# Four-layer graph network: carry between adjacency visits on TensorE, constants in a PSUM bank, and paired half-height products in the first edge stage

### Which function is being tuned?

```python
# layer 0, per edge (tfn = normed x)
wk = relu(edge_features @ k_w1 + k_b1) @ k_w2 + k_b2
wv = relu(edge_features @ v_w1 + v_b1) @ v_w2 + v_b2
k = tensor_product(x_dst, edge_sh, wk, Cqk)      # sum over d, s of x*sh*C, times wk
v = tensor_product(x_dst, edge_sh, wv, Cv)
attn = einsum('ehd,ehd->eh', q[edge_src], k)      # then softmax per segment, weighted sum of v
# layer 2, three times; the kernel uses a dense matrix of edge counts for the sum
agg = segment_sum(h[src], dst, n)
# layer 3, per edge
h1 = concat(x[src], x[dst], edge_attr) @ W1 + b1
h1 = silu((h1 - mean) * rsqrt(var + eps) * gamma + beta)
msgs = h1 @ W2 + b2;  agg = segment_sum(msgs, dst, n)
```

### What was edited?

- Adjacency: VectorE no longer adds the previous block. Each visit's product ends with an f32 product of the identity with the previous visit's block (or with an all-zero slot when the group is new; TensorE reads the slot number into a register), and ScalarE copies the bank into `acc`.
- Layer 0: the second-weight products of keys and values are issued side by side, into two banks. The first edge product is made for two steps at once every second step, into `bH` and `bS`, from one `ef` buffer whose halves hold an odd and an even step; `w1` is held on both halves.
- Layer 3: the scale and shift rows and the ramp of the one-hot are copied once to PSUM bank 4 and read from there.

```diff
...
+                                sp.wait_ge(h_ps.h, h_ps.at(t + 1))
+                                nc.sync.sem_inc(S("sp_turn").h, 1)
+                                sp.dma_start(ef[D - D * par:P - D * par, :], a["ef"][:, bass.ds((t + 2) * SC, SC)]).then_inc(ef_in[par].h, 16)
                                 n = (r + 2) % RING
                                 if known_ge(t, 2):
                                     sp.wait_ge(q_got[par].h, q_got[par].at(i * (16 * CH)))
                                 sp.dma_start(idx[:, n, :], a["idx"][bass.ds(t + 2, 1)].rearrange("t p j -> p (t j)")).then_inc(idx_in[n].h, 16)
                             if known_lt(t, T):
-                                if known_ge(t, 2):
-                                    sp.wait_ge(h_ps.h, h_ps.at(t - 1))
-                                sp.dma_start(ef[D:P, par, :], a["ef"][:, bass.ds(t * SC, SC)]).then_inc(ef_in[par].h, 16)
...
-                        def heads_in(t, par, i):
-
-                            pe.wait_ge(ef_in[par].h, ef_in[par].at((i + 1) * 16))
-                            if known_ge(t, 1):
-                                pe.wait_ge(hid_ok.h, hid_ok.at(t))
-                            nc.tensor.matmul(bH[:], w1[D:P, :], ef[D:P, par, :], start=True, stop=True).then_inc(h_ps.h, 1)
+                        def rows_in(t, par, i):
+
                             pe.wait_ge(x_got[par].h, x_got[par].at((i + 1) * (16 * CH)))
                             if known_ge(t, 1):
                                 pe.wait_ge(z_ok.h, z_ok.at(t))
                             for c in range(CH):
                                 mm = nc.tensor.transpose(bX[:, c * P:(c + 1) * P], gx[:, par, c, :], ident[:])
                             mm.then_inc(xT.h, 1)
+
+                        def hidden_in(t, par, i):
+
+                            odd, even = slice(0, D), slice(D, P)
+                            if known_ge(t, 1):
+                                pe.wait_ge(ef_in[1].h, ef_in[1].at((i + 1) * 16))
+                                pe.wait_ge(hid_ok.h, hid_ok.at(t))
+                                if known_lt(t, T - 1):
+                                    pe.wait_ge(ef_in[0].h, ef_in[0].at((i + 2) * 16))
+                                    if known_ge(t, 2):
+                                        pe.wait_ge(arg_ok.h, arg_ok.at(t - 1))
+                                nc.tensor.matmul(bH[:], w1[odd, :], ef[odd, :], start=True, stop=True).then_inc(h_ps.h, 1)
+                                if known_lt(t, T - 1):
+                                    nc.tensor.matmul(bS[:], w1[even, :], ef[even, :], start=True, stop=True).then_inc(h_ps.h, 1)
+                            else:
+                                pe.wait_ge(ef_in[0].h, ef_in[0].at(16))
+                                nc.tensor.matmul(bH[:], w1[even, :], ef[even, :], start=True, stop=True).then_inc(h_ps.h, 1)
 
...
                                 if isinstance(t, int) and t == 1:
+                                    pe.wait_ge(wk_ok.h, wk_ok.at(1))
                                     pe.wait_ge(wv_ok.h, wv_ok.at(1))
                                 if known_ge(t, 2):
                                     pe.wait_ge(o_ok.h, o_ok.at(t - 1))
                                 nc.tensor.matmul(bW[:], w2[0:D, :], hid[0:D, par, :], start=True, stop=True).then_inc(wk_ps.h, 1)
+                                nc.tensor.matmul(bO[:], w2[D:P, :], hid[D:P, par, :], start=True, stop=True).then_inc(wv_ps.h, 1)
                             if known_lt(t, T - 1):
-                                heads_in(*nxt)
+                                rows_in(*nxt)
+                                if par == 0 or not known_ge(t, 0):
+                                    hidden_in(*nxt)
                             if mid:
-                                pe.wait_ge(wk_ok.h, wk_ok.at(t + 1))
-                                nc.tensor.matmul(bW[:], w2[D:P, :], hid[D:P, par, :], start=True, stop=True).then_inc(wv_ps.h, 1)
                                 pe.wait_ge(z_ok.h, z_ok.at(t + 1))
                                 if known_ge(t, 1):
...
+                                if par == 0 and known_lt(t, T - 2):
+                                    pe.wait_ge(hid_ok.h, hid_ok.at(t + 3))
                                 nc.tensor.matmul(bS[:], headsum[:], qk[:], start=True, stop=True).then_inc(s_ps.h, 1)
...
-                            if known_lt(t, T - 1):
-                                act.wait_ge(h_ps.h, h_ps.at(t + 2))
-                                if known_ge(t, 1):
-                                    act.wait_ge(wv_ps.h, wv_ps.at(t))
-                                nc.scalar.activation(hid[:, 1 - par, :], bH[:], ACT.Relu, bias=b1[:]).then_inc(hid_ok.h, 1)
                             if mid:
                                 act.wait_ge(wv_ps.h, wv_ps.at(t + 1))
-                                if known_ge(t, 1):
-                                    act.wait_ge(val_ok.h, val_ok.at(t))
-                                nc.scalar.activation(wv[:], bW[:], ACT.Identity, bias=b2[:, 1:2]).then_inc(wv_ok.h, 1)
+                                if known_ge(t, 2):
+                                    act.wait_ge(val_ok.h, val_ok.at(t - 1))
+                                nc.scalar.activation(wv[:, par, :], bO[:], ACT.Identity, bias=b2[:, 1:2]).then_inc(wv_ok.h, 1)
+                            if known_lt(t, T - 1) and (par == 0 or not known_ge(t, 0)):
+                                act.wait_ge(h_ps.h, h_ps.at(t + 2))
+                                nc.scalar.activation(hid[:, 1 - par, :], bH[:], ACT.Relu, bias=b1[:]).then_inc(hid_ok.h, 1)
+                                if known_ge(t, 0) and known_lt(t, T - 2):
+                                    act.wait_ge(h_ps.h, h_ps.at(t + 3))
+                                    nc.scalar.activation(hid[:, par, :], bS[:], ACT.Relu, bias=b1[:]).then_inc(hid_ok.h, 1)
                             if known_ge(t, 1):
...
-                        chain(dve, nc.vector.memset(acc[:, RING - 1, :], 0.0))
+                        chain(dve, nc.vector.tensor_scalar(turn_i[:], turn_i[:], RING - 1, None, ALU.bitwise_and))
+                        chain(dve, nc.vector.tensor_scalar(slot_f[:], turn_i[:], float(-RING), None, ALU.add))
+                        chain(dve, nc.vector.tensor_tensor(slot_f[:], slot_f[:], same[0:1, :], ALU.mult))
+                        chain(dve, nc.vector.tensor_scalar(slot_i[:], slot_f[:], float(RING), None, ALU.add))
+                        nc.vector.memset(acc[:], 0.0).then_inc(slot_ok.h, 1)
 
                         def body(v, r, i):
                             if known_lt(v, VIS):
...
                                     nc.vector.tensor_scalar(lo_hot[:, r, j, :], base[:], key[:, 1, j, bass.ds(v, 1)], None, ALU.is_equal)
                                     ins = nc.vector.tensor_scalar(hot[:, r, j, :], ramp[:], key[:, 0, j, bass.ds(v, 1)], None, ALU.is_equal)
                                 ins.then_inc(hot_ok.h, 1)
-                            if known_ge(v, 1):
-                                b, c = (r - 1) % RING, (r - 2) % RING
-                                dve.wait_ge(acc_ps.h, acc_ps.at(v))
-                                if known_ge(v, RING + 1):
-                                    dve.wait_ge(put[b].h, put[b].at((i if r else i - 1) * 16))
-                                if known_ge(v, 2):
-                                    dve.wait_ge(acc_ok.h, acc_ok.at(v - 1))
-                                nc.vector.scalar_tensor_tensor(out=acc[:, b, :], in0=acc[:, c, :], scalar=same[:, bass.ds(v - 1, 1)],
-                                                               in1=bank[b][:, 0:GW], op0=ALU.mult, op1=ALU.add).then_inc(acc_ok.h, 1)
-                        run_ring(dve, body, VIS, after=1)
+                        run_ring(dve, body, VIS)
 
                     @block.tensor
                     def _(pe):
@@ -1350,9 +1371,23 @@
                             if known_ge(v, RING):
                                 pe.wait_ge(acc_ok.h, acc_ok.at(v - (RING - 1)))
                             for j in range(CH):
-                                mm = nc.tensor.matmul(bank[r][:, 0:GW], lo_hot[:, r, j, :], hot[:, r, j, :], start=(j == 0), stop=(j == CH - 1))
-                            mm.then_inc(acc_ps.h, 1)
+                                nc.tensor.matmul(bank[r][:, 0:GW], lo_hot[:, r, j, :], hot[:, r, j, :], start=(j == 0), stop=False)
+                            slot = nc.tensor.value_load(slot_i[0:1, bass.ds(v, 1)], min_val=0, max_val=RING)
+                            if known_ge(v, 1):
+                                pe.wait_ge(acc_ok.h, acc_ok.at(v))
+                            nc.tensor.matmul(bank[r][:, 0:GW], ident[:], acc[:, bass.ds(slot, 1), :].rearrange("p o w -> p (o w)"),
+                                             start=False, stop=True).then_inc(acc_ps.h, 1)
```

(42 more changed lines are left out.)

### Where does the old version spend its time?

One profiled execution on the slowest core, in us unless ns is written; L12 is line 12 of the kernel. 1 busy time (PEld: TensorE's weight loads), 2 busy tenths in 40 slices (PEclk: granted clock), 3 DMA queues, 4 the chain that ended last, 5 costly groups with the idle time before them and its releaser, 6 DMA issues. The chain is left out here.

```text
span 7043.9 us, 110103 instructions
## 1 busy us (share of the span) xinstructions
PE 5450.6 (77%) x21867; PEld 3056.4 (43%) x21868; DVE 4771.9 (68%) x10130; ACT 1761.9 (25%) x4758; POOL 3336.0 (47%) x3240
## 2 busy tenths in 40 slices
PE   1667658999999999999995488888756567676665
PEld 0212123444444444444442466666433355555564
DVE  5999976888888888878875266777721235555554
ACT  0000002222222222222221000000101147777772
POOL 1000006555555555555552377777100057777771
PEclk9555559999999999999997577777877768889986
DMA  2222228888888888888882244444166633333330
GB/s 66 97 96 96 96 85 180 185 183 183 182 183 182 185 184 183 183 183 183 184 184 60 56 102 98 101 101 101 47 229 229 229 85 91 87 90 87 89 90 14
DMA packets 769771, 928.19 MB, mean 132 GB/s; under 512 B 220176, under 2 KB 514861, under 8 KB 769354
## 3 DMA queue, kind: packets, MB, share of 16 engines
q1 hardware_dynamic: 665764, 736.38, 39.9%
q0 software_dynamic: 103856, 190.18, 12.4%
HBM read 754.70 MB, written 171.39 MB: 131 GB/s over the span
## 5 line engine op out<-in xcount | busy, mean ns | idle before, releaser
L626 POOL DMA_INDIRECT gx<-tab_dup,idx x784 | 834.5, 1064 | 1170.4 <-DMA idx<-in_idx 931.8
L1655 POOL DMA_INDIRECT gx<-tab_q,idx x784 | 912.8, 1164 | 959.0 <-DMA idx<-in_idx 723.7
L633 POOL DMA_INDIRECT gq<-tab_q,idx x784 | 741.1, 945 | 855.1 <-PE bank L658 674.6
L667 PE MATMUL bank<-z,cv 128*128 128x512 f32 (+1 forms) x1960 | 957.4, 602 | 0.0
L981 POOL DMA_INDIRECT gx<-tab,idx x784 | 750.2, 957 | 407.8 <-issue 232.3
L667 PE MATMUL bank<-z,ck 128*128 128x512 f32 (+1 forms) x1960 | 931.7, 612 | 0.0
L1353 PE MATMUL bank<-adj_hot,adj_lo_hot 128*128 128x400 f16 x1568 | 574.3, 519 | 260.9 <-DVE adj_hot L1333 260.9
L1673 PE MATMUL bank<-vw,oe 128*128 (+1 forms) x1640 | 440.6, 356 | 354.6 <-issue 219.6
L767 DVE TENSOR_TENSOR z<-bank,sh 128x2560 f32<-128x2560 f32 x196 | 553.7, 2825 | 195.1 <-PE bank L650 195.1
L1027 PE MATMUL bank<-msg,oh 128*96 128x260 f32 x1824 | 622.6, 501 | 46.3 <-DVE msg L1191 45.4
L667 PEld LDWEIGHTS bank<-z,ck 128*128 128x128 f32 (+1 forms) x1960 | 339.5, 188 | 578.4 <-issue 578.4
(11 more groups left out here) (387 smaller groups left out, 9279.3 us busy)
## 6 DMA issues: line engine op xcount, KB each, us to landing
sh<-in_sh SPq DMA_DIRECT2D x196, 640.0 KB
ablk<-adj SPq DMA_DIRECT2D x36, 3200.0 KB, 19.1
sh<-in_sh SPq DMA_DIRECT2D x196, 512.0 KB
adj<-adj_acc SPq DMA_DIRECT2D x392, 200.0 KB, 1.9
dT<-dloc_row SPq DMA_DIRECT2D x401, 192.0 KB
rows<-o SPq DMA_DIRECT2D x196, 272.0 KB, 3.8
rst<-reset_add SPq DMA_DIRECT2D x196, 256.0 KB, 3.3
rows<-gx SPq DMA_DIRECT2D x196, 136.0 KB, 3.0
```

Source lines behind the costliest of these rows:

```text
L626: nc.gpsimd.indirect_dma_start(out=gx[:, par, j, :], out_offset=None, in_=tab_dup, in_offset=bass.IndirectOffsetOnAxis(ap=idx[:, r, j:j + ...
L633: nc.gpsimd.indirect_dma_start(out=gq[:, par, j, :], out_offset=None, in_=tab_q, in_offset=bass.IndirectOffsetOnAxis(ap=idx[:, r, CH + j:C ...
L667: mm = nc.tensor.matmul(bankx[:], coef[r, j, :], z[r, par, j, :], start=(j == first), stop=(j == last))
L1655: nc.gpsimd.indirect_dma_start(out=gx[:, q, c, :], out_offset=None, in_=tab_q, in_offset=bass.IndirectOffsetOnAxis(ap=index, axis=0)).then ...
```

### What were the times without the change?

| | |
|---|---|
| median of 3 runs | 7049.02 us |
| profiled execution's own time | 7045.71 us |
| its span | 7043.9 us |
| mean granted TensorE clock | 0.836 |
| PE / DVE / ACT / POOL busy | 77% / 68% / 25% / 47% |

### Did it help?

Slower: a run takes 14.5% more time than it did.

The changed kernel takes 8070.02 us (median of 4 runs, 8068.8 to 8079.46), against 7047.58 us before (4 runs): 1.1451 of the time, 95% interval 1.1435 to 1.1467. That is 1022 us more, where 260 us less was forecast. The profiled execution took 8079.46 us, with a span of 8077.6 us.

The account below looks back on a forecast made before the run. The prediction took VectorE to bound the adjacency, TensorE the first edge stage and GpSimd's gathers the last. Savings of 95 + 50 + 115 = 260 us gave 6790 us, range 6660 to 6950.

Parts of the forecast that it names:

- 50 us gained there: First edge stage, TensorE 96% busy: one slot and its wait dropped, half a slot added; 0.25 us on 196 steps.
- The reasoning: First edge stage: little of the saved TensorE time reaches the end, since VectorE's scans release TensorE; about 50 us.
- The adjacency: Adjacency: taking the carry off VectorE saves 0.24 us on each of 392 visits, about 95 us.
- a mixed clock: Adjacency: a saturated TensorE should be granted more, but loop gaps may pull the clock back; 1.88 us a visit taken.
- The way named for a slower end: Adjacency at half clock, 2.9 us a visit (306 us more), gathers not shortened: near 7300 us; slower overall given 0.05.
- the forecast's 1.55: Adjacency: VectorE's time per visit once the carry's 0.64 us is removed, about 1.55 us.
- The last edge stage: Last edge stage: GpSimd's gathers set the pace; constants in PSUM shorten them, ceiling 172 us, 115 us taken.
- The mechanism: Last edge stage: VectorE products with two SBUF operands hold GpSimd up, 219 ns a gather.
- the share kept by the other engines: Last edge stage: ScalarE at 358 us of 500 and TensorE at 345 keep part of the 172 us; 115 us left.

### Why was the prediction wrong?

**The main cause.** The change made the kernel slower by 1022 us because SyncE, which issues all loads of the first edge stage but the gathers, in program order, was made to wait for the first edge product at the head of its step, in front of the loads of the spherical harmonics (`sh`), of the gather indices (`idx`) and of the scans' reset rows (`rst`). That product is now made for two steps at once and comes just when VectorE needs the `sh` of the first of them, for the product of the gathered rows with the harmonics (z). In the changed kernel's trace 97 of 196 z products wait for that load, 1252.6 us together, 12.9 us each; of one such wait of 12.7 us, 2.6 us lie between the start of the pair of products and the first issue of `sh`, and 9.4 us between that issue and z. With the `ef` load and its wait moved behind the other loads, and nothing else changed, the kernel took 6737.66 us, 0.9559 of the time before (interval 0.9542 to 0.9576). With a wait for that product put ahead of `sh` in the kernel before, where it is made for one step at a time, and no other change, the kernel took 9064.03 us (one run).

**Which step of the prediction failed.** The sum looked at TensorE's slots and VectorE's chain in the first edge stage and counted 50 us gained there. It took the moved load of the edge features (`ef`) for free: SyncE's queue appears in no term, and in no rival. The diff shows the move plainly. Before, SyncE waited for the product of step t-2 before it loaded `ef` and `sh` of step t; after, for the product of step t. In the trace before, the first issue of `sh` came 12.7 us ahead of its z product on average, held back by the wait in front of the load of `rst`, not by the one for the first edge product. In the changed kernel it comes, in every second step, 2.6 us after the rows that z needs are ready, and from that issue to z pass 9.5 us (means).

**The landing time.** From the last issue of `sh` to the z product that waits for it went 7.8 us on average in the changed kernel, where the loads of both steps of the pair, some 1.3 MB each, are asked for within 8 us. The burst is not the reason: in the kernel before with the added wait, where one step's loads are asked for at a time, it was 7.8 us too. By the Trainium skill's page "DMA: Bandwidth & Descriptors", section "Issuing engines are not separate DMA queues", transfers interleave on the same 16 engines whoever starts them, so issuing the late load from another engine would save little of the transfer itself. It would keep the loads of `sh` clear of the wait, as moving the wait last did. No run here tried another issuing engine.

**The second loss, through the clock.** With the stall of 12.9 us in every pair the granted clock of the stage fell from 1.00 to 0.83, a mean of its two levels. With the loads of `sh` alone moved ahead of the wait, and stalls of 2.3 us, it was 0.96; with the wait put last, 1.00. In the pair looked at, the four transposes of `num` behind the stall took 1.09 us, against 0.66 us before, and VectorE waited 3.81 us for the head sums instead of 1.25. From the z product before it to the stalled one went 25.2 us, from there to the next 15.6 us, against 13.7 us. The stage lost 13.4 us per pair of steps, and z waited 12.9 us where it had waited 0.9 for its transposes; the 1.4 us between are put down to the lower clock.

**What the first edge stage really gains.** With the wait out of the way both pairings together bring 18.5 us (2675.8 to 2657.3 us), not 50. The reasoning held in kind: VectorE's chain, z, product and two scans, releases TensorE's transposes, and the freed slots turn into waits for it (1.0 us a step). The size was off. Before, the distance from z to the head sums (TensorE's product over the heads) was 7.78 and 7.87 us in alternate steps. With both pairings it is 7.80 us in the step that holds the pair of first products, which gains nothing, and 7.64 us in the other, which saves 0.23 us. The forecast gave 0.25 us to both.

**The adjacency** was forecast at 95 us and gained 177 us: 1.67 us a visit instead of 2.12. The forecast had 1.7 us a visit for a TensorE at the full clock and 2.9 at the half clock, and took 1.88 between them; the term was mis-sized because it gave TensorE a mixed clock. Before, VectorE set the pace, TensorE waited 261 us for its one-hot rows in all, was busy 69% of the time and was granted 0.53. With the f32 carry product TensorE is busy 97% of the time, is granted 1.00 and now sets the pace itself. It waits for VectorE once, and VectorE, which shows as 99% busy, starts every visit 0.15 us after the carry product of four visits before ends, since that frees its buffer. The way named for a slower end, a half clock in this stage, did not come. The carry had held VectorE for 0.54 us a visit and not for its full length of 0.64, since the next instruction starts before it ends. Without it VectorE would need about 1.58 us, an estimate from these figures; the forecast's 1.55 is near this, though its own figures, 2.12 less 0.64, give 1.48.

**The last edge stage** was forecast at 115 us and gained 113.9 us. The mechanism was right; that the share kept by the other engines, which was not worked out, came so close is luck in part. The gather's mean on GpSimd fell from 1164 to 952 ns when VectorE's three products took their constants from PSUM, while those products kept their length (scale 674 and 670 ns, shift 680 and 674). Of the gathers that ran beside the shift product 177 of 190 took over 1000 ns before, and none of 225 after. The Trainium skill's page "SBUF — State Buffer", section "Who interferes with whom", says that a VectorE instruction with two SBUF inputs contends with a GpSimd instruction that reads SBUF, and one with at most one SBUF input, outside its two-port modes, does not. The traces agree, 212 ns per gather on average. Moving the constants by themselves was not tried; the attribution rests on these overlaps.

**The sum.** The three stages give -177, -114 and +1310 us, together 1018 us; the medians differ by 1022 us. With the wait moved they give -177.6, -114.5 and -18.5, together 311 us; the medians differ by 309 us.

### What carries over to other kernels?

Read a diff queue by queue, the one that only issues loads included: here a wait put ahead of a load delayed every load behind it in that engine's program. For each such wait, compare when it is released with when the first load behind it is needed, and demand the landing time between the two (here 9.4 to 11.4 us from the first issue of `sh` to the z product that waited for it). A wait that costs nothing because it was released long ago can cost much when it is moved to a later product; put the load that needs it last in the issuing order.

### What did the hardware show that was not expected?

With more work TensorE was granted a higher clock and did its old work faster. In the adjacency, at 69% busy in groups of four products, it was granted 0.53; with two more f32 records per visit it was 97% busy and was granted 1.00. The four f16 products of a visit took 0.84 us where they had taken 1.46. The carry's own two records take 0.93 us, and still a visit became 0.45 us shorter: TensorE had been busy for 1.47 us of 2.12 and is now busy for 1.61 us of 1.67. Whether the added product or the shorter visits brought the clock up was not tested apart.
